# The order of ScalarE's and VectorE's steps in a convolution and 7-product matrix kernel

## The chip, the cores and the metric

The kernel runs on one core of a Trainium2 chip. The metric is the device time of one launch in microseconds (us); the time before is the median of three runs.

## The reference

The input x is (32 images, 64 channels, 1024 positions) in float32. What is computed, cut to its core:

```python
# cond: grouped convolution, 4 groups, 9 taps, padding 4, and a shift per image and channel
y = lax.conv_general_dilated(x, weight, (1,), [(4, 4)], feature_group_count=4)   # (32, 64, 1024)
y = y + einsum('nd,od->no', cond_128, c_weight)[:, :, None] + bias[None, :, None]
# ffn: a product over the positions with a matrix of signs
w = kernel.astype(x.dtype) * 2.0 - 1.0                                           # (1024, 1024)
out = x + scale * einsum('bsi,if->bsf', y, w)
```

## The kernel before

**Tiling.** Two images (2 x 64 channels = 128 rows) make a pair; the 16 pairs are taken two at a time, as 8 "doubles" d = 0 to 7, each with a pair r = 0 and a pair r = 1. For each pair the input (`x_nat`, 128 x 1024) is first copied by position modulo 8 into `x_phase` (`to_phases`, ScalarE, L442), then rearranged by eight DMAs from `x_phase` into `x_blk`, so that 128 partitions hold 8 positions x 16 channels (`to_blocks`, the sync engine's queue SP, L231). The convolution is then a small matmul of the blocks with a Toeplitz matrix of the taps.

**Convolution.** For d = 0 and 1 it is direct (`conv`, 16 matmuls for half a pair). From d = 2 it is a fast form with three matmul groups for each pair (`fast_conv`, L808, 24 matmul instructions for a pair, in the order m = 1, 0, 2). Its inputs are `dif` (two subtractions on GpSimd for each pair, `differences`, L401) and `odd` (one copy on ScalarE for each pair, `odd_blocks`, L454). Both read `x_blk` and both wait for its DMAs. In the profile the buffers of r = 0 are called `set` and those of r = 1 `w_bytes`, in whose bytes they lie. VectorE makes the convolution's output from PSUM in three instructions for each pair (`fast_y`, L596, L601, L603); the matmul group m = 1 of the next pair waits for the first of them (`mid_ok`). `to_parity` then sends the output by eight DMAs for a double, issued from ScalarE's queue (L464), to `y_sum`.

**Product.** The product over the 1024 positions is done with the seven products P1 to P7 of a Strassen-Winograd scheme for each double. The left operands are A11, A12, A22 (parts of `y_sum`) and S1 to S4 (sums made by `combine` on VectorE, L622; S1 = A21 + A22, S2 = S1 - A11, S3 = A11 - A21, S4 = A12 - S2). The right operands are sign matrices B and their sums T. Each left operand is split into a rounded high part (`high_part`, a cast on ScalarE, L485, into `hi`) and the remainder (`low_part`, a subtraction on VectorE, L632, into `lo`). "A" stands for A11 and A12 together, "S12" for S1 and S2, "S34" for S3 and S4. A product is 4 matmuls with `hi` and then 4 with `lo` (`product`, L827). VectorE adds the PSUM results to `x_nat` (`sum_up`, L643), by the names C11_P2, C11_P1, C12_A, C22_C, C22_A, C12_C, C21_A, in this order through a double. C21_A of double d is done at the start of step d + 1, and P1 of d + 1 waits for it.

**Order of the work.** Every engine runs a list written out by hand, strictly in order, and semaphores tie the lists together. A step d (1 to 7) is: TensorE takes P2(d), P1(d), fast_conv(d+1) for r = 0 and 1, P6, P5, P7, P3, P4. VectorE takes C21_A(d-1), S3(d), low S12(d), S4(d), C11_P2, C11_P1, fast_y(d+1, 0), low A22(d), fast_y(d+1, 1), in step 1 also `last_signs` (the sign sums T4, two instructions), C12_A, low S34, C22_C, C22_A, low A(d+1), S1(d+1), C12_C, S2(d+1). ScalarE takes high A22(d), odd(d+1, 0), high S34(d), odd(d+1, 1), the phases of d + 2 for both pairs, the parity DMAs of d + 1, high A(d+1), high S12(d+1). GpSimd runs the differences of (d+1, 0) and (d+1, 1), the second only after S4(d) is done. SP issues the blocks of (d+2, 0) when that pair's phases are written, a load, the blocks of (d+2, 1), a load, and the stores of d.

Steps with d up to 5 have phases and blocks of d + 2; steps with d up to 6 have a convolution of d + 1. The wait that ScalarE makes for blocks is this one:

```python
def wait_blocks(eng, d, r, h):              # for d > 0
    eng.wait_ge(blk_in[r][h], 16 * GROUPS * d)
```

Of the kernel before, what the change touches and what calls it, by code (L numbers as in the profile page):

```python
# [37 lines left out]
KH = B // 2  # L38
# [51 lines left out]
def conv_product_kernel(nc, x, cond, bias, weight, c_weight, w_bool, scale, shift_dram, out):  # L90
# [4 lines left out]
    with ctx:  # L95
# [6 lines left out]
        def sem(name):  # L102
            return ctx.enter_context(nc.semaphore(name))
# [84 lines left out]
        s_ok = {k: sem(f"ok_{k}") for k in s_sum}  # L188
# [9 lines left out]
        def runs(d, ahead):  # L198

            return d + ahead // 2 < DOUBLES  # L200
# [4 lines left out]
        def order(d, r):  # L205

            return 2 * (d - 2) + r
# [26 lines left out]
        def first_blocks(eng, of, r):  # L234

            eng.wait_ge(phase_ok[r], B)
            for h in range(2):
                for a in FIRST_BLOCKS[of, h]:
                    to_block(eng, r, a, blk_first[r][of, h])
# [120 lines left out]
        @block.gpsimd  # L360
        def _(pool):
            pool.dma_start(bias_rows[:, :], bias.to_broadcast([N, C])).then_inc(bias_in, 16)

            nc.gpsimd.memset(ident[:, :], 0.0).then_inc(ident_zero, 1)
            pool.wait_ge(ident_zero, 1)
            nc.gpsimd.affine_select(out=ident[:, :], in_=ident[:, :], compare_op=ALU.not_equal, fill=1.0,
                                    base=0, pattern=[[-1, C]], channel_multiplier=1).then_inc(ident_ok, 1)
            nc.gpsimd.memset(ones[:, :], 1.0).then_inc(ones_ok, 1)
            nc.gpsimd.memset(x_nat[:, :, 0:PAD], 0.0).then_inc(pads_ok, 1)
            nc.gpsimd.memset(x_nat[:, :, PAD + L:PAD + L + PAD], 0.0).then_inc(pads_ok, 1)  # L370
            pool.dma_start(scale_col[:, :], scale.to_broadcast([P, 1])).then_inc(scale_in, 16)
            first_blocks(pool, "POOL", 0)
            first_blocks(pool, "POOL", 1)
            shift_by_image = shift_dram.rearrange("a (i j o) -> (a i) j o", i=2, j=PAIRS)
            pool.wait_ge(shift_ok, 1)
            pool.dma_start(shift_by_image.rearrange("i j o -> j i o"), shift_rows[:, :]).then_inc(shift_out, 16)
            pool.wait_ge(x_first[2], 16)
            for h in range(2):
                wait_blocks(pool, 0, 0, h)
            nc.gpsimd.tensor_copy(x_phase[0][:, :, 0:M + 1],  # L380
                                  x_nat[:, 2, :].rearrange("r (m q) -> r q m", q=B)).then_inc(phase_ok[0], B)
            pool.wait_ge(shift_out, 16)
            for i in range(2):
                pool.dma_start(shift[i * K:(i + 1) * K].rearrange("p j o -> p (j o)"),
                               shift_by_image[i:i + 1].rearrange("i j o -> i (j o)").to_broadcast([K, PAIRS * C])
                               ).then_inc(shift_in, 16)

            def differences(d, r):

                if d > 2:  # L390
                    pool.wait_ge(m_done[0], order(d - 1, r) + 1)
                    pool.wait_ge(m_done[2], order(d - 1, r) + 1)
                elif r == 1:
                    for k in ("B11", "B12", "B21", "B22", "T3"):
                        pool.wait_ge(sign_ok[k], KH)
                for h in range(2):
                    wait_blocks(pool, d, r, h)
                if r == 1:
                    pool.wait_ge(s_ok["S4"], d - 1)
                for e in range(2):  # L400
                    nc.gpsimd.tensor_tensor(dif[r][:, e], x_blk[r][:, :, e:e + M:2], x_blk[r][:, :, e + 1:e + 1 + M:2][:, :, 0:K],  # L401
                                            ALU.subtract).then_inc(dif_ok[r], 1)

            for d in range(2, DOUBLES):
                for r in range(2):
                    differences(d, r)

        @block.scalar
        def _(act):
# [35 lines left out]
            def odd_blocks(d, r):  # L445

                if d > 2:
                    act.wait_ge(m_done[1], order(d - 1, r) + 1)
                elif r == 1:
                    for k in ("B11", "B12", "B21", "B22", "T3"):  # L450
                        act.wait_ge(sign_ok[k], KH)
                for h in range(2):
                    wait_blocks(act, d, r, h)
                nc.scalar.copy(odd[r], x_blk[r][:, :, 1:1 + M:2]).then_inc(odd_ok[r], 1)  # L454

            def to_parity(d, r):

                act.wait_ge(lo_ok["A" if r == 0 else "A22"], d - 1)
                for k in (("S2", "S3", "S4") if r == 0 else ("S1", "S3")):
                    act.wait_ge(s_ok[k], d - 1)  # L460
                for p, made in ((0, y_even_ok), (1, y_odd_ok)):
                    act.wait_ge(made, order(d, r) + 1)
                    for i in range(2):
                        act.dma_start(y_sum[r][p::2, i], y_two[r][i * K:(i + 1) * K, p]).then_inc(y_in[r], 16)  # L464
# [6 lines left out]
            def high_part(k, d):  # L471

                if k in ("S12", "S34"):
                    for part in SPLITS[k]:
                        act.wait_ge(s_ok[part], d)
                elif d == 1:
                    act.wait_ge(y_ok, 12 if k == "A" else 16)
                else:
                    act.wait_ge(y_in[0 if k == "A" else 1], 16 * 4 * (d - 1))
                if d > 1:  # L480
                    for part in SPLITS[k]:
                        act.wait_ge(done[PRODUCT_OF[part]], d - 1)
                else:
                    act.wait_ge(plain_done, {"A": 6, "S12": 1, "S34": 8, "A22": 4}[k])
                nc.scalar.copy(parts(hi_all, k), group(k)).then_inc(hi_ok[k], 1)  # L485

            def step(d):
                high_part("A22", d)
                if runs(d, 2) and d > 1:
                    odd_blocks(d + 1, 0)  # L490
                high_part("S34", d)
                if runs(d, 2):
                    odd_blocks(d + 1, 1)
                if runs(d, 4):
                    to_phases(d + 2, 0)
                    to_phases(d + 2, 1)
                if runs(d, 2):
                    to_parity(d + 1, 0)
                    to_parity(d + 1, 1)
                    high_part("A", d + 1)  # L500
                    high_part("S12", d + 1)

# [24 lines left out]
        def _(dve):  # L527
# [96 lines left out]
            def low_part(k, d):  # L624

                dve.wait_ge(hi_ok[k], d)
                if d > 1:
                    for part in SPLITS[k]:
                        dve.wait_ge(done[PRODUCT_OF[part]], d - 1)
                else:  # L630
                    dve.wait_ge(plain_done, {"A": 6, "S12": 1, "S34": 8, "A22": 4}[k])
                nc.vector.tensor_tensor(parts(lo_all, k), group(k), parts(hi_all, k).bitcast(F32), ALU.subtract  # L632
                                        ).then_inc(lo_ok[k], 1)
# [35 lines left out]
            def first_double():  # L669
# [35 lines left out]
                    combine(k, 1)  # L705
                plain_sum("E")
                low_part("S12", 1)

            def last_signs():

                dve.wait_ge(sign_ok["B21"], KH)
                dve.wait_ge(plain_done, len(PLAIN))
                for u in (slice(0, KH // 2), slice(KH // 2, KH)):
                    sign_sums("T4", plain("B21", u), ALU.subtract, plain("T2", u), u)

            def step(d):
                if d > 1:
                    sum_up("C21_A", d - 1)
                    combine("S3", d)
                    low_part("S12", d)  # L720
                    combine("S4", d)
                sum_up("C11_P2", d)
                sum_up("C11_P1", d)
                if runs(d, 2):
                    fast_y(d + 1, 0)
                low_part("A22", d)
                if runs(d, 2):
                    fast_y(d + 1, 1)
                if d == 1:
                    last_signs()  # L730
                sum_up("C12_A", d)
                low_part("S34", d)
                sum_up("C22_C", d)
                sum_up("C22_A", d)
                if last(d):
                    finish_last(d)
                else:
                    low_part("A", d + 1)
                    combine("S1", d + 1)
                    sum_up("C12_C", d)  # L740
                    combine("S2", d + 1)
# [158 lines left out]
```

## Time and profile before

| what | us |
|---|---|
| median of 3 runs | 176.22 (176.02 to 176.41) |
| the profiled execution's own time | 176.22 |
| its span in the profile | 174.3 |
| TensorE matmul busy | 165.2 (95%) |
| TensorE weight load busy | 138.0 (79%) |
| VectorE busy | 137.8 (79%) |
| ScalarE busy | 71.8 (41%) |
| GpSimd busy | 37.0 (21%) |

The profile shows one execution. The span runs from the first to the last instruction; the time holds 1.92 us more, around it. A busy share is an average over the whole span, and an engine with a small share can still stand in the way if its list is held by one wait. PE is TensorE's matmuls, PEld its weight loads, DVE VectorE, ACT ScalarE, POOL GpSimd, SPq and ACTq the queues of the sync engine and of ScalarE that issue DMAs.

### The profile page before, as it was taken

How to read it: one execution, taken by the hardware profiler on the slowest of the kernel's cores; microseconds unless marked ns; L12 is line 12 of the kernel's file. 1: busy time of each engine (PE TensorE's matmuls, PEld its weight loads, DVE VectorE, ACT ScalarE, POOL GpSimd, SP SyncE). 2: the span in 40 equal slices, each digit the busy share in tenths (PEclk: the TensorE clock that was granted, in tenths of full speed). 3: DMA queues.
4: the chain of work that ended last, by engine and by line, in shares of the span. 5: the costliest groups of instructions: out<-in, count | busy, mean ns of one | idle time of the engine just before them, and what ended most of it. 6: DMA issues, size and time to landing. Idle time of an engine off the chain costs nothing.

```text
span 174.3 us, 2764 instructions
## 1 busy us (share of the span) xinstructions
PE 165.2 (95%) x914; PEld 138.0 (79%) x914; DVE 137.8 (79%) x180; ACT 71.8 (41%) x68; POOL 37.0 (21%) x43
## 2 busy tenths in 40 slices
PE   7699999999999989999999999999999999997991
PEld 2287988988887769988798889887998899885881
DVE  4643673996999899859997799679977998599651
ACT  3210898451691218820691259223862260214000
POOL 4230420004140244007130244014400540000000
PEclk9999999999999999999999999999999999999999
DMA  5576778787798977498877889896988575505006
GB/s 200 137 146 205 304 156 195 145 204 175 111 337 251 258 178 293 101 253 214 207 251 166 252 143 331 243 257 112 285 248 226 88 264 113 127 25 219 0 0 241
DMA packets 27485, 33.38 MB, mean 191 GB/s; under 512 B 3536, under 2 KB 19856, under 8 KB 27472
## 3 DMA queue, kind: packets, MB, share of 16 engines
q1 hardware_dynamic: 22176, 25.63, 54.2%
q10 hardware_dynamic: 4912, 6.78, 14.3%
q0 software_dynamic: 384, 0.81, 2.2%
q8 instruction: 7, 0.11, 0.3%
q14 instruction: 6, 0.05, 0.1%
HBM read 10.06 MB, written 8.40 MB: 106 GB/s over the span
## 4 chain that ended last, share of the span: by engine, by line
PE 74%; DVE 7%; DMA 7%; ACTq 3%; SPq 3%; issue 3%; ACT 0%; DVEq 0%
PE ps_A L827 23%; PE ps_conv L808 15%; PE ps_C L827 12%; PE ps_conv L785 9%; PE ps_B L827 4%; DMA taps_nat<-weight 3%; SPq L231 3%; DVE sums L622 3%; DVE lo L632 3%; DMA x_nat<-x 2%; PE ps_B L844 2%; PE ps_A L844 2%; PE ps_C L844 2%; ACTq L464 2%; DMA y_sum<-y_two 2%
## 5 line engine op out<-in xcount | busy, mean ns | idle before, releaser
L485 ACT CAST hi<-sums 128x1024 fp32r<-128x1024 f32 x14 | 14.7, 1050 | 45.1 <-DVE sums L622 33.9
L643 DVE SCALAR_TENSOR_TENSOR x_nat<-ps_A,scale_col,x_nat 128x512 f32<-128x512 f32 x27 | 20.2, 748 | 15.4 <-PE ps_A L827 14.7
L401 POOL TENSOR_TENSOR set<-x_blk 128x512 f32<-128x512 f32 x12 | 16.8, 1416 | 69.4 <-DMA x_blk<-x_phase 69.4
L442 ACT COPY x_phase<-x_nat 128x1032 f32<-128x1032 f32 x13 | 27.2, 2133 | 1.8 <-DMA x_nat<-x 1.8
L827 PE MATMUL ps_A<-sign_T,hi 128*128 128x512 f32 x80 | 22.5, 403 | 1.2 <-DVE x_nat L643 1.1
L485 ACT CAST hi<-y_sum 128x1024 fp32r<-128x1024 f32 (+1 forms) x14 | 11.7, 833 | 26.5 <-DMA y_sum<-y_two 19.1
L827 PE MATMUL ps_A<-sign_T,lo 128*128 128x512 f32 x80 | 21.9, 395 | 0.0
L827 PEld LDWEIGHTS ps_A<-sign_T,hi 128*128 128x128 f32 x80 | 14.5, 189 | 4.8 <-issue 2.0
L827 PEld LDWEIGHTS ps_A<-sign_T,lo 128*128 128x128 f32 x80 | 15.0, 189 | 3.8 <-DVE lo L632 0.3
L808 PEld LDWEIGHTS ps_conv<-toeplitz,set 128*128 128x128 f32 x144 | 16.9, 192 | 0.9 <-issue 0.4
L808 PE MATMUL ps_conv<-toeplitz,w_bytes 128*128 128x128 f32 x144 | 17.2, 276 | 0.4 <-DVE y_two L596 0.4
L785 PEld LDWEIGHTS ps_conv<-toeplitz,x_blk 128*128 128x128 f32 x128 | 16.3, 207 | 1.3 <-issue 0.8
L808 PE MATMUL ps_conv<-toeplitz,set 128*128 128x128 f32 x144 | 17.1, 275 | 0.0
L401 POOL TENSOR_TENSOR w_bytes<-x_blk 128x512 f32<-128x512 f32 x12 | 12.3, 1047 | 22.6 <-DVE sums L622 15.3
L808 PEld LDWEIGHTS ps_conv<-toeplitz,w_bytes 128*128 128x128 f32 x144 | 16.6, 192 | 0.6 <-DVE y_two L596 0.6
L632 DVE TENSOR_TENSOR lo<-sums,hi 128x1024 fp32r<-128x1024 f32 x14 | 17.0, 1213 | 0.0
L785 PE MATMUL ps_conv<-toeplitz,x_blk 128*128 128x128 f32 x128 | 16.4, 291 | 0.0
L632 DVE TENSOR_TENSOR lo<-y_sum,hi 128x1024 fp32r<-128x1024 f32 (+1 forms) x14 | 14.1, 1007 | 0.0
L622 DVE TENSOR_TENSOR sums<-y_sum 128x512 f32<-128x512 f32 x14 | 13.1, 939 | 0.1
L643 DVE SCALAR_TENSOR_TENSOR x_nat<-ps_C,scale_col,x_nat 128x512 f32<-128x512 f32 x14 | 10.4, 746 | 0.4 <-PE ps_C L827 0.4
L601 DVE TENSOR_TENSOR y_two<-ps_conv,y_two 128x512 f32<-128x512 f32 x12 | 8.3, 692 | 0.7 <-DVE y_two L596 0.3
L827 PE MATMUL ps_A<-sign_B,hi 128*128 128x512 f32 x28 | 7.8, 401 | 0.8 <-DVE x_nat L643 0.7
(108 smaller groups left out, 236.9 us busy)
## 6 DMA issues: line engine op xcount, KB each, us to landing
x_nat<-x SPq DMA_DIRECT2D x16, 512.0 KB, 4.3
out<-x_nat SPq DMA_DIRECT2D x15, 512.0 KB, 4.8
x_blk<-x_phase SPq DMA_DIRECT2D x118, 64.5 KB, 3.0
y_sum<-y_two ACTq DMA_DIRECT2D x48, 128.0 KB, 3.3
w_bytes<-w_bool SPq DMA_DIRECT2D x2, 512.0 KB, 6.7
shift<-shift_dram POOLq DMA_DIRECT2D x2, 256.0 KB, 4.2
x_blk<-x_phase ACTq DMA_DIRECT2D x6, 64.5 KB, 3.8
x_blk<-x_phase POOLq DMA_DIRECT2D x4, 64.5 KB, 3.0
```

The costliest lines, as they stand in the source:

```text
L231: eng.dma_start(x_blk[r][:, 2 * g + i, 0:M + 1], x_phase[r][a * CG:(a + 1) * CG, :, 0:M + 1]).then_inc(landed, 16)
L401: nc.gpsimd.tensor_tensor(dif[r][:, e], x_blk[r][:, :, e:e + M:2], x_blk[r][:, :, e + 1:e + 1 + M:2][:, :, 0:K], ALU.subtract).then_inc(di ...
L442: nc.scalar.copy(x_phase[r][:, :, 0:M + 1], line(d, r, 0, PAD + L + PAD).rearrange("r (m q) -> r q m", q=B)).then_inc(phase_ok[r], B)
L485: nc.scalar.copy(parts(hi_all, k), group(k)).then_inc(hi_ok[k], 1)
L601: nc.vector.tensor_tensor(even, ps_conv[:, 0], uneven, ALU.add).then_inc(y_even_ok, 1)
L622: nc.vector.tensor_tensor(operand(k), operand(left), operand(right), op).then_inc(s_ok[k], 1)
L632: nc.vector.tensor_tensor(parts(lo_all, k), group(k), parts(hi_all, k).bitcast(F32), ALU.subtract).then_inc(lo_ok[k], 1)
L643: nc.vector.scalar_tensor_tensor(there, bank[b], scale2_col[:, :], there, ALU.mult, ALU.add).then_inc(summed[k], 1)
L785: now = nc.tensor.matmul(ps_conv[:, i, g].rearrange("m u o -> m (u o)"), x_blk[r][:, 2 * g + i, s:s + M], toeplitz[:, s, g].rearrange("r u ...
L808: now = nc.tensor.matmul(ps_conv[:, m, g].rearrange("m u o -> m (u o)"), of.rearrange("r b k -> r (b k)"), toeplitz[:, taps, g].rearrange( ...
L827: now = nc.tensor.matmul(dest, part[of][:, u, :], signs[SIGNS_OF[k]][:, KH - 1 - u, c:c + dest.shape[-1]], start=start and u == 0 and part ...
L844: now = nc.tensor.matmul(bank[b], part[of][:, u, :], signs[k][:, KH - 1 - u, :], start=opens and u == 0 and part is hi, stop=not opens and ...
```

## The change

It has four parts. GpSimd's differences of r = 1 no longer wait for S4(d). ScalarE takes high S34(d) and odd(d+1, 1) ahead of high A22(d), and the copy odd for r = 0 moves from the start of step d + 1 to step d: it stands as odd(d+2, 0) behind the parity DMAs of d + 1 and ahead of high A(d+1) and high S12(d+1). On VectorE low S12(d) moves from between S3 and S4 to behind C11_P1. And the sign sums T4, which stood in step 1 behind fast_y(2, 1), stand at the end of `first_double`, ahead of C11_P2(1).

```diff
@@ differences (GpSimd)
                 for h in range(2):
                     wait_blocks(pool, d, r, h)
-                if r == 1:
-                    pool.wait_ge(s_ok["S4"], d - 1)
                 for e in range(2):
                     nc.gpsimd.tensor_tensor(dif[r][:, e], ...
@@ step (ScalarE)
             def step(d):
-                high_part("A22", d)
-                if runs(d, 2) and d > 1:
-                    odd_blocks(d + 1, 0)
                 high_part("S34", d)
                 if runs(d, 2):
                     odd_blocks(d + 1, 1)
+                high_part("A22", d)
                 if runs(d, 4):
                     to_phases(d + 2, 0)
                     to_phases(d + 2, 1)
                 if runs(d, 2):
                     to_parity(d + 1, 0)
                     to_parity(d + 1, 1)
+                if runs(d, 4):
+                    odd_blocks(d + 2, 0)
+                if runs(d, 2):
                     high_part("A", d + 1)
                     high_part("S12", d + 1)
@@ first_double and step (VectorE)
                 low_part("S12", 1)
-
-            def last_signs():
-
                 dve.wait_ge(sign_ok["B21"], KH)
                 dve.wait_ge(plain_done, len(PLAIN))
-                for u in (slice(0, KH // 2), slice(KH // 2, KH)):
+                for u in (LOW, HIGH):
                     sign_sums("T4", plain("B21", u), ALU.subtract, plain("T2", u), u)
 
             def step(d):
                 if d > 1:
                     sum_up("C21_A", d - 1)
                     combine("S3", d)
-                    low_part("S12", d)
                     combine("S4", d)
                 sum_up("C11_P2", d)
                 sum_up("C11_P1", d)
+                if d > 1:
+                    low_part("S12", d)
                 if runs(d, 2):
                     fast_y(d + 1, 0)
                 low_part("A22", d)
                 if runs(d, 2):
                     fast_y(d + 1, 1)
-                if d == 1:
-                    last_signs()
                 sum_up("C12_A", d)
```

## Rows read from the trace of the kernel before

**Rows 1.** Busy time by stretch: us, busy us of each engine, granted clock, DMA.

```profile
84.08:102.53 18.45, 18.45 (x104) 15.98 (x105) 15.99 (x23) 9.51 (x10) 4.72 (x4) 1.00 0.82 221
```

**Rows 2.** The waits: engine, line, releaser, us in total, times, longest.

```profile
ACT hi L485 <- DMA y_sum<-y_two: 19.1, 5, 6.3
...
PE ps_A L827 <- DVE x_nat L643: 1.8, 2, 1.1
```

**Rows 3.** The chain that ended last: start us, us, engine and line; one step.

```profile
86.18 5.36 PE ps_conv L808 x48
91.53 1.86 PE ps_A L827 x8
```

**Rows 4.** Timeline of ScalarE in step 3: start us, us, line, operation, idle before.

```profile
84.30 0.61 ACT L485 CAST hi<-y_sum 128x512 fp32r<-128x512 f32 x1
...
86.34 1.05 ACT L485 CAST hi<-sums 128x1024 fp32r<-128x1024 f32 x1 [0.85 <-issue]
87.30 0.68 ACT L454 COPY w_bytes<-x_blk 128x512 f32<-128x512 f32 x1
87.88 2.11 ACT L442 COPY x_phase<-x_nat 128x1032 f32<-128x1032 f32 x1
...
96.21 1.05 ACT L485 CAST hi<-y_sum 128x1024 fp32r<-128x1024 f32 x1 [4.18 <-issue]
```

**Rows 5.** Timeline of SP's queue and of GpSimd, the blocks of double 5.

```profile
90.08 7.17 SPq L231 DMA_DIRECT2D x_blk<-x_phase  x8
...
99.33 2.66 POOL L401 TENSOR_TENSOR set<-x_blk 128x512 f32<-128x512 f32 x2 [10.84 <-DMA x_blk<-x_phase]
...
105.14 2.05 POOL L401 TENSOR_TENSOR w_bytes<-x_blk 128x512 f32<-128x512 f32 x2 [3.14 <-DMA x_blk<-x_phase]
```

**Rows 6.** Timeline of VectorE, end of step 3, start of step 4.

```profile
97.82 1.21 DVE L632 TENSOR_TENSOR lo<-y_sum,hi 128x1024 fp32r<-128x1024 f32 x1
...
98.95 0.68 DVE L622 TENSOR_TENSOR sums<-y_sum 128x512 f32<-128x512 f32 x1
...
99.55 0.74 DVE L643 SCALAR_TENSOR_TENSOR x_nat<-ps_C,scale_col,x_nat 128x512 f32<-128x512 f32 x1
...
100.21 0.87 DVE L622 TENSOR_TENSOR sums<-sums,y_sum 128x512 f32<-128x512 f32 x1
...
101.00 0.74 DVE L643 SCALAR_TENSOR_TENSOR x_nat<-ps_A,scale_col,x_nat 128x512 f32<-128x512 f32 x1
```

**Rows 7.** Timeline, steps 1 and 5: phase copies and first differences; P1 of double 6.

```profile
48.94 2.10 ACT L442 COPY x_phase<-x_nat 128x1032 f32<-128x1032 f32 x1
...
59.74 3.04 POOL L401 TENSOR_TENSOR set<-x_blk 128x512 f32<-128x512 f32 x2 [9.20 <-DMA x_blk<-x_phase]
...
124.93 2.13 ACT L442 COPY x_phase<-x_nat 128x1032 f32<-128x1032 f32 x1
...
136.87 2.50 POOL L401 TENSOR_TENSOR set<-x_blk 128x512 f32<-128x512 f32 x2 [10.93 <-DMA x_blk<-x_phase]
...
139.59 1.08 PE L827 MATMUL ps_A<-sign_B,hi 128*128 128x512 f32 x4
```

**Rows 8.** Timeline of VectorE while GpSimd runs: low A(2) and S1(3).

```profile
59.84 2.03 DVE L632 TENSOR_TENSOR lo<-y_sum,hi 128x1024 fp32r<-128x1024 f32 x1
...
80.27 1.53 DVE L622 TENSOR_TENSOR sums<-y_sum 128x512 f32<-128x512 f32 x1
```

**Rows 9.** Timeline of step 1: odd (2, 1), differences, fast_y, convolution of (2, 1), T4.

```profile
48.34 0.70 ACT L454 COPY w_bytes<-x_blk 128x512 f32<-128x512 f32 x1 [0.31 <-DMA x_blk<-x_phase]
...
48.49 2.05 POOL L401 TENSOR_TENSOR w_bytes<-x_blk 128x512 f32<-128x512 f32 x2 [4.17 <-DMA x_blk<-x_phase]
...
49.30 0.68 DVE L596 TENSOR_TENSOR y_two<-ps_conv,shift 128x512 f32<-128x512 f32 x1
...
50.04 2.94 PE L808 MATMUL ps_conv<-toeplitz,w_bytes 128*128 128x128 f32 x24 [0.41 <-DVE y_two L596]
...
53.74 2.35 DVE L560 TENSOR_TENSOR sign_T<-sign_B,sign_T 128x1024 fp32r<-128x1024 f32 x2
```

## The prediction

> **What bounds the kernel now.** I read the busy times by stretch first. In a middle step TensorE's matmuls are busy in 18.45 of 18.45 us, at the full granted clock, while VectorE has 15.99 us of work and ScalarE 9.51 [rows 1]. So TensorE is the bound from step to step, and anything that is to gain must close one of its gaps. The waits say how much is there: behind the start, P1 and P6 waited 1.8 us in all for a PSUM sum of VectorE [rows 2], and the convolution of (2, 1) waited 0.41 us for `fast_y` [rows 9]. The chain of waits agrees: it is nearly only TensorE, 5.36 us of convolution and products of 1.86 us each [rows 3]. Then the timelines of the engines that feed it, where the question is how much room each edit's new place has. ScalarE reaches high A(4) at 96.21 us [rows 4], but the blocks of (5, 0), which it does not need for that, land only when GpSimd starts on them, at 99.33 us [rows 5]. That pair of numbers decides this case.
>
> **The removed GpSimd wait.** The differences of r = 1 now start when their blocks land. In step 3 they already did, at 105.14 us, 5.8 us behind those of r = 0 [rows 5]. They cost TensorE nothing, as its matmul groups of r = 1 come later. But the wait kept them off the time of S3 and S4, which have two SBUF inputs. The rows show what such a meeting costs: low A(2) took 2.03 us beside GpSimd against 1.21 alone, S1(3) 1.53 against 0.68 alone [rows 8, 6]. So 0 to 0.85 for each instruction met.
>
> The Trainium skill ("SBUF — State Buffer", section "Who interferes with whom") goes further: a VectorE instruction with two SBUF inputs and a GpSimd instruction that reads SBUF take the shared interface exclusively, the loser waiting for the whole instruction of the other. By that S3 or S4 could lose about 2 us where I take 0.8, and the sum below would come to about 194.5. The rows show delays of 0.82 and 0.85 us, which is less than either, so the sum keeps to them.
>
> **ScalarE's list: the part that sets the sum.** High S34 ahead of A22 is harmless: high A22(d) takes 0.61 us [rows 4] and its reader, low A22, stands behind `fast_y` on VectorE. But odd(d+2, 0) now stands ahead of high A(d+1), and odd waits for the blocks of (d+2, 0), issued by SP only after the phase copy of the same step. Behind it in ScalarE's list stand high A(d+1) and high S12(d+1); for high A waits VectorE's low A(d+1), and behind low A in VectorE's list stand S1, C12_C, S2 and C21_A; for C21_A waits P1(d+1). It is queueing behind an early wait, once in each of steps 1 to 5.
>
> Call T the start of the phase copy of (d+2, 0) and L the landing of its blocks. L - T was 10.8 us in step 1, 11.45 in step 3 and 11.94 in step 5 [rows 7, 4, 5], three of five such spans. Of it about 2.2 is the copy, 7.2 the eight issues and the rest the last transfer [rows 4, 5]. Nothing in the change shortens this; I take 11.2. Then from L on:
> - odd 0.68 and high A 1.05 [rows 4]: 1.73.
> - low A to S1 1.13, S1 to C12_C 0.60, C12_C to S2 0.66, S2 to C21_A 0.79, all start to start [rows 6]: 3.18. C21_A therefore starts at L + 4.9, ends at L + 5.65, and P1(d+1) starts some 0.15 later.
> - C21_A to S3 0.67, S3 and S4 0.68 each, priced like S1, as low S12 no longer stands between them [rows 6]: 2.03, so S4 ends at L + 6.94.
> - high S34 0.07 later, 0.96 to the next start, odd(d+1, 1) 0.58, high A22 0.55 (start to start, 0.61 long) [rows 4]: 2.16. Here the next T stands: L + 9.1.
>
> To this comes what the differences take from VectorE. Those of (d+2, 0) start at L and take 2.1 us undisturbed, so they meet low A (from L + 1.73) a little: 0.4. Those of (d+2, 1) start near L + 5.8, on top of S3 and S4: 0.8, from bounds of 0 and 1.7. The new loop takes 11.2 + 9.1 + 1.2 = **21.5 us** for a step, against 18.45 us. TensorE's own work fits inside and is no longer the bound: it runs with about 3 us of pauses per step, before the low half of P2 and before P1.
>
> **VectorE's list in step 1.** T4 takes 2.35 us [rows 9] and moves ahead of C11_P2(1) and so ahead of fast_y(2, 0), which started at 49.30. GpSimd's two differences run at 48.49 us [rows 9] on top of it; T4 has two SBUF inputs, so up to 2 x 0.8 more. fast_y(2, 0) moves to about 53.2 and the convolution of (2, 1) from 50.04 to about 53.9 (the wait that was 0.41 us becomes 4). Half of 5.36 and six products of 1.86 [rows 3] later P1(2) starts, near 67.7. In return the sums of step 1 no longer stand behind T4, which frees TensorE about 0.5 us later in that step; the loop eats it.
>
> ScalarE in step 1: odd(2, 1) still starts at 48.34 on its blocks [rows 9]; with high A22 behind it, T1 = 48.34 + 0.58 + 0.55 = 49.5 (before 48.94). L1 = 60.3. From L1 the loop would give T2 = 70.4; from the convolution that T4 made late (P4(1) done near 65.9, then C21_A, S3, S4 and the rest) it gives 71.0. I take 70.7. That is, the T4 move costs little on top, because the step waits for the blocks anyway.
>
> **VectorE's list in later steps.** Low S12 behind C11_P1 moves fast_y(d+1, 0) later. Up to step 5 that lies beside the loop's slack. In step 6, with no blocks to wait for, the order before was full without a gap, and C11_P1 must wait for P1's end before low S12 may run; with a meeting with the differences of (7, 1) the convolution of (7, 1) waits 0.1 to 1.5 us. I take 0.5. In step 7 S4 and low S12 change places around C11_P2 and C11_P1: P6 starts 0.1 earlier, its low half no earlier. Nothing.
>
> **The sum.** T5 = 70.7 + 3 x 21.5 = 135.2 (before 124.93 [rows 7]). P1(6) starts at T5 + 11.2 + 5.8 + 0.4 = 152.6, against 139.59 before [rows 7]: 13.0 us later. What follows P1(6) has neither phases nor the moved odd copy and is TensorE's own pace; with the 0.5 of step 6 the span of 174.3 becomes 187.8. The profiled execution took 1.92 us more than its span, and its time is the median, 176.22. So 187.8 + 1.9 = **189.7 us**, 7.6% slower.
>
> The ends: with L - T at 10.8 and no meeting at all the loop takes 19.9, T5 is 129.7, P1(6) 146.3 and the time about 183. With 11.94, and 2.4 for meetings, it takes 23.4, P1(6) comes at 160 and the time is 197.5.
>
> **The rivals.**
> - *The blocks land sooner.* SP's eight issues took 7.2 us, while eight later ones took less, as the y DMAs are issued from ScalarE at the same time. If in the stretched step the two no longer overlap, L - T shrinks by up to 2 us: loop 19.2 to 19.5, P1(6) near 143.5, time 178 to 182. Against it: y is ready at the same place relative to T, since both hang on S4.
> - *The odd copy's wait is covered, only T4 costs.* That would need blocks landing within what VectorE's slack behind high A allows. High A ended at 97.26 and low A started at 97.82 [rows 4, 6]: 0.56 us of slack there; the landing was 3.1 us too late for it. If it held, the time would be 176.2 + 3.9 - 0.5 = 179.6.
> - *Faster.* The same cover, and T4 off VectorE's list without delaying fast_y (if the sums of step 1 were waiting for something else). Then S4 earlier by 1.2 us in each step and C12_A(1) earlier by 2.35 close the waits of rows 2: at most 1.8 us, so 174.4. It decides from the point where blocks land no later than about 0.5 us behind high A's old start; none of the rows is near.
> - *The clock.* With pauses in TensorE in each step, the granted clock, 1.00 in rows 1, could fall from 2.4 to 1.2 GHz. The convolution and P1 would take 14.4 in place of 7.2 us, TensorE's chain from P1 to P4 would end some 24 us after P1's start, C21_A would wait for it, and the loop would come to about 24: time near 199. The skill ("TensorE: Matmul & The Clock Gate", the section on the clock gate) warns that long idle gaps take the clock down. Against it: the longest single pause in the loop is about 2 us, and 1 us pauses before left the clock alone.
>
> **How the numbers follow.** Forecast with the loop of 21 to 23 us: 0.72. Blocks sooner: 0.14. Covered, T4 only: 0.04. Faster or equal: 0.04. Clock: 0.06. The range is 181 to 196: it reaches into the first rival and leaves out the others and the far end of the meetings. A difference of 0.2% is about what a measurement of this kernel can tell from none: faster by more than that 0.03, within it 0.01, slower 0.96.
>
> **What would show it.** High A(2) to high A(6) start right behind an odd copy of `set`, some 0.7 us after GpSimd's first difference of that step, and are no longer released by the y DMA. From phase copy to phase copy 21 to 22.5 us. P1 waits for the sum C21_A about 2 us in each of steps 2 to 6. The convolution of (2, 1) waits some 4 us. S3 or S4 takes more than 1 us beside the differences of r = 1. I am wrong if high A starts before the blocks land, or if the steps stay under 19.5 us.

## The result, and the profile after

The changed kernel takes 191.25 us (median of 4 runs, 189.34 to 194.82) against 176.12 us; the ratio is 1.078 (95% interval 1.072 to 1.085). The ratio leaves out the three slow ones among the seven runs of the changed kernel, at 193.1 to 194.8 us with a mean granted clock of 0.95 to 0.96, so it lies below the quotient of the two medians; what made them slow, no run here shows. In microseconds it is 13.8 (0.078 x 176.1), and differences between kernels below are worked out from such ratios. The profiled execution took 189.35 us with a span of 187.5 us, against 174.3 us before.

TensorE was busy in 95% of the span and is now busy in 90%; VectorE went from 79% to 74%. The matmul instructions are the same 914; what came on top is mostly waits, and 2.6 us in one group of matmuls (below). The waits of the changed kernel, with engine, line, releaser, total, times and longest (ScalarE's line numbers moved by two, VectorE's by one, TensorE's by five):

```profile
ACT set L452 <- DMA x_blk<-x_phase: 27.8, 4, 7.4
...
ACT hi L483 <- DMA y_sum<-y_two: 7.0, 1, 7.0
...
PE ps_A L822 <- DVE x_nat L642: 6.1, 5, 1.4
PE ps_conv L803 <- DVE y_two L595: 5.4, 4, 3.5
```

The first line did not exist before: the odd copy of r = 0 now waits for the blocks, in steps 2 to 5. In step 1 it did not: there ScalarE issued the y DMAs until 60.60 us, and the copy started at 60.72, 0.9 us behind the landing at 59.79. The wait of high A for the y DMAs [rows 2] went from 19.1 to 7.0 us, as high A stands behind the odd copy. The two last lines are TensorE's waits. Of the 6.1 us, 5.2 stand ahead of P1 in steps 3 to 6, and 0.9 ahead of P6 in step 7, where 1.06 us stood before. Of the 5.4 us ahead of convolutions 3.5 belong to step 1.

The same on ScalarE's timeline in step 3 (start us, us), which answers to [rows 4]:

```profile
94.15 2.09 ACT L440 COPY x_phase<-x_nat 128x1032 f32<-128x1032 f32 x1
...
105.26 0.67 ACT L452 COPY set<-x_blk 128x512 f32<-128x512 f32 x1 [7.00 <-DMA x_blk<-x_phase]
105.83 1.05 ACT L483 CAST hi<-y_sum 128x1024 fp32r<-128x1024 f32 x1
110.40 1.05 ACT L483 CAST hi<-sums 128x1024 fp32r<-128x1024 f32 x1 [3.52 <-issue]
113.11 1.05 ACT L483 CAST hi<-sums 128x1024 fp32r<-128x1024 f32 x1 [1.67 <-DVE sums L621]
114.06 0.68 ACT L452 COPY w_bytes<-x_blk 128x512 f32<-128x512 f32 x1
114.64 0.61 ACT L483 CAST hi<-y_sum 128x512 fp32r<-128x512 f32 x1
115.16 2.08 ACT L440 COPY x_phase<-x_nat 128x1032 f32<-128x1032 f32 x1
```

From the start of the phase copy (T) to the landing of its blocks it takes 11.1 us. High A runs right behind the odd copy. Then a chain through VectorE leads to high S34 and to the next T, which stands 9.9 us behind the landing. VectorE, GpSimd and TensorE in the same stretch, which answer to [rows 5, 6, 8]:

```profile
105.31 2.06 POOL L399 TENSOR_TENSOR set<-x_blk 128x512 f32<-128x512 f32 x2 [13.83 <-DMA x_blk<-x_phase]
106.91 1.55 DVE L631 TENSOR_TENSOR lo<-y_sum,hi 128x1024 fp32r<-128x1024 f32 x1 [2.26 <-ACT hi L483]
...
110.25 0.73 DVE L642 SCALAR_TENSOR_TENSOR x_nat<-ps_A,scale_col,x_nat 128x512 f32<-128x512 f32 x1
110.91 0.67 DVE L621 TENSOR_TENSOR sums<-y_sum 128x512 f32<-128x512 f32 x1
111.51 1.52 DVE L621 TENSOR_TENSOR sums<-y_sum,sums 128x512 f32<-128x512 f32 x1
...
110.90 3.04 POOL L399 TENSOR_TENSOR w_bytes<-x_blk 128x512 f32<-128x512 f32 x2 [3.53 <-DMA x_blk<-x_phase]
...
111.13 1.16 PE L822 MATMUL ps_A<-sign_B,hi 128*128 128x512 f32 x4 [1.41 <-DVE x_nat L642]
```

Low A (1.55 in place of 1.21) and S4 (1.52 in place of 0.68) are the two that met GpSimd. C21_A ends at 110.98, and P1(4) starts at 111.13.

A second loss stands in step 1. TensorE there waited 3.54 us for `fast_y` (0.41 before, [rows 9]), and then ran its 24 matmuls in 5.49 us in place of 2.94. The timeline row and the stretch (us, busy of PE, PEld, DVE, ACT, POOL, granted clock, DMA):

```profile
53.22 5.49 PE L803 MATMUL ps_conv<-toeplitz,w_bytes 128*128 128x128 f32 x24 [3.54 <-DVE y_two L595]
...
53.20:58.30 5.10, 5.08 (x24) 5.09 (x25) 3.26 (x5) 0.46 (x1) 0.00 (x0) 0.50 0.84 175
```

The granted clock was 0.50 there, the lower of the two levels.

### The profile page after: what moved, and what is told of

Read it like the earlier page. It is cut to its first block and busy times, and to the rows that moved or that the text cites. A ratio compares the mean times of both kernels' runs of the same rounds, so it can differ in the third digit from the quotient of the medians.

```text
span 187.5 us, 2763 instructions
## 1 busy us (share of the span) xinstructions
PE 168.9 (90%) x914; PEld 140.9 (75%) x914; DVE 139.2 (74%) x180; ACT 71.4 (38%) x68; POOL 37.6 (20%) x43
## 5 line engine op out<-in xcount | busy, mean ns | idle before, releaser
L483 ACT CAST hi<-sums 128x1024 fp32r<-128x1024 f32 x14 | 14.7, 1049 | 38.9 <-DVE sums L621 19.8
L399 POOL TENSOR_TENSOR set<-x_blk 128x512 f32<-128x512 f32 x12 | 12.8, 1088 | 79.2 <-DMA x_blk<-x_phase 79.2
L803 PE MATMUL ps_conv<-toeplitz,w_bytes 128*128 128x128 f32 x144 | 20.2, 304 | 5.4 <-DVE y_two L595 5.4
L803 PEld LDWEIGHTS ps_conv<-toeplitz,w_bytes 128*128 128x128 f32 x144 | 19.0, 215 | 6.3 <-DVE y_two L595 6.1
L399 POOL TENSOR_TENSOR w_bytes<-x_blk 128x512 f32<-128x512 f32 x12 | 16.8, 1422 | 22.3 <-DMA x_blk<-x_phase 22.3
L631 DVE TENSOR_TENSOR lo<-y_sum,hi 128x1024 fp32r<-128x1024 f32 (+1 forms) x14 | 14.6, 1044 | 7.8 <-ACT hi L483 7.8
L452 ACT COPY set<-x_blk 128x512 f32<-128x512 f32 x6 | 4.0, 666 | 34.8 <-DMA x_blk<-x_phase 27.8
L621 DVE TENSOR_TENSOR sums<-y_sum 128x512 f32<-128x512 f32 x14 | 10.9, 776 | 0.1
```

The source lines that it names most:

```text
L621: nc.vector.tensor_tensor(operand(k), operand(left), operand(right), op).then_inc(s_ok[k], 1)
L803: now = nc.tensor.matmul(ps_conv[:, m, g].rearrange("m u o -> m (u o)"), of.rearrange("r b k -> r (b k)"), toeplitz[:, taps, g].rearrange( ...
```

## The experiments

The "odd wait" is the odd copy's wait for its blocks ahead of high A.

**e1: the kernel before with the odd copy moved alone.**

```diff
-                if runs(d, 2) and d > 1:
-                    odd_blocks(d + 1, 0)
...
                     to_parity(d + 1, 1)
+                if runs(d, 4):
+                    odd_blocks(d + 2, 0)
+                if runs(d, 2):
                     high_part("A", d + 1)
```

> The kernel before with one edit: the odd copy of (d+2, 0) moved ahead of high A(d+1). Theory 1 (queueing): high A(2) to high A(6) start right behind that copy, about 0.6 us after the blocks land. T to T takes about 21.2 us (10.8 to 11.5 to the landing, 9.1 behind it, 1.1 for low S12, which still stands ahead of S4), P1(6) starts near 150, the time is 185 to 188. Rival (T4 and TensorE's clock made the loss, the odd wait lies in slack): at most 180.

Measured: 182.9 us, ratio 1.038 (1.033 to 1.043): 6.7 us slower. Below the forecast 185 to 188, and above the rival's 180. ScalarE in step 3, and S4 and the differences of r = 1 behind it:

```profile
89.52 2.12 ACT L442 COPY x_phase<-x_nat 128x1032 f32<-128x1032 f32 x1
...
100.20 0.67 ACT L454 COPY set<-x_blk 128x512 f32<-128x512 f32 x1 [6.52 <-DMA x_blk<-x_phase]
...
107.58 0.68 DVE L623 TENSOR_TENSOR sums<-y_sum,sums 128x512 f32<-128x512 f32 x1
...
108.42 2.06 POOL L401 TENSOR_TENSOR w_bytes<-x_blk 128x512 f32<-128x512 f32 x2 [6.11 <-DVE sums L623]
...
109.86 2.13 ACT L442 COPY x_phase<-x_nat 128x1032 f32<-128x1032 f32 x1
```

The mechanism is there in each step, T to T 20.9, 19.9, 20.3 and 20.0 us. But a step is up to 1.3 us shorter than the 21.2 I had. From the landing to the next T it takes 9.7 us: GpSimd still waits for S4, so S4 meets nobody and takes 0.68 us. And from T to the landing it takes 10.2 to 11.2.

**e3 and e4: T4 early alone, and with TensorE kept busy in the pause.** e4's extra matmuls write zeros to a free bank and are not used.

```diff
                 low_part("S12", 1)
+                dve.wait_ge(sign_ok["B21"], KH)
+                dve.wait_ge(plain_done, len(PLAIN))
+                for u in (LOW, HIGH):
+                    sign_sums("T4", plain("B21", u), ALU.subtract, plain("T2", u), u)
...
-                if d == 1:
-                    last_signs()
@@ e4 only, TensorE, step 1
                     fast_conv(d + 1, 0)
+                    if d == 1:
+                        pe.wait_ge(plain_summed["C"], 1)
+                        for _ in range(15):
+                            nc.tensor.matmul(bank["C"], warm[:, 0:P], warm[:, :], start=True, stop=True)
                     fast_conv(d + 1, 1)
```

> The kernel before with T4 made ahead of C11_P2(1), nothing else. Theory 1: TensorE waits some 3.5 us ahead of the convolution of (2, 1), that convolution takes 5.4 us in place of 2.7 at the lower clock, P1(2) starts 4.5 us later than before, and as the later steps have no loop to hide it the whole time is 4 to 5 us longer: 180.7. Rival (the loss of step 1 is made good by slack in later steps): under 178.

> As the run before it (T4 ahead of C11_P2(1)), with 15 matmuls of zeros (128 x 128 by 512) into the free bank C between the convolutions of (2, 0) and (2, 1), where TensorE otherwise waits; their result is not used. Theory 1 (the clock fell because of the pause): the convolution of (2, 1) takes 2.7 us again with a granted clock of 1.00, and the time is about 2.4 us shorter than that of T4 alone: 178.3. Rival (those matmuls are slow for another reason, such as fast_y reading PSUM beside them): no shorter than T4 alone.

Measured: e3 180.6 us, ratio 1.021 (1.013 to 1.030), as expected. e4 179.6 us, ratio 1.022 (1.015 to 1.028), where 178.3 was expected. The convolution of (2, 1) and the stretch behind its start, e3:

```profile
53.22 4.27 PE L803 MATMUL ps_conv<-toeplitz,w_bytes 128*128 128x128 f32 x24 [3.54 <-DVE y_two L596]
...
53.20:56.00 2.80, 2.78 (x19) 2.79 (x19) 2.60 (x5) 0.00 (x0) 0.00 (x0) 0.75 0.79 140
```

and e4:

```profile
53.48 2.94 PE L803 MATMUL ps_conv<-toeplitz,w_bytes 128*128 128x128 f32 x24 [0.28 <-DVE y_two L596]
...
53.20:56.00 2.80, 2.52 (x22) 2.53 (x23) 2.73 (x6) 0.06 (x1) 0.00 (x0) 1.00 0.75 122
```

With the pause filled the clock stays at 1.00 and the matmuls take their usual time. So the pause took the clock down. What was lost differs between the executions: 1.3 us in e3's profile, 2.6 in the changed kernel's. The mean granted clock of a whole run says little about it: one run of e3 at 1.00 took 178.4 us two at 0.98 to 0.99 took 180.6 and one at 0.96 took 181.8, but all four runs of e4, with the pause filled, read 0.98. The times of e3 and e4 do not differ by more than their intervals, so what the filled pause is worth is shown by the traces alone: P1(2) started at 67.49 us in e4 and at 68.76 in e3.

**e2, e9 and e5: the changed kernel less the odd wait, less the T4 move, and with the pause filled.**

```diff
@@ e2 (ScalarE)
-                if runs(d, 4):
-                    odd_blocks(d + 2, 0)
-                if runs(d, 2):
                     high_part("A", d + 1)
                     high_part("S12", d + 1)
+                if runs(d, 4):
+                    odd_blocks(d + 2, 0)
@@ e9 (VectorE)
                     fast_y(d + 1, 1)
+                if d == 1:
+                    last_signs()
@@ e5 (TensorE): the 15 matmuls of e4
```

> The changed kernel with the odd copy put behind high A(d+1) and high S12(d+1), all else as changed. Theory 1: the loop through the block landing is gone, steps 2 to 5 take 18.4 to 18.8 us again, and what is left is the late P1(2) of step 1 (69.9 against 65.4) and about 1 us in step 6: 180.5 to 182. Rival (the odd wait is covered): 187 to 189.

> The changed kernel with T4 back behind fast_y(2, 1) in step 1. Theory 1: no pause and no lower clock at the convolution of (2, 1); P1(2) starts near 66, T2 comes 2.5 to 3 us earlier than in the changed kernel (69.6 to 70), the later steps are as long as there: 186 to 187. If the changed kernel's spread of 189 to 195 came from the clock falling in that pause, the spread here is under 1.5 us. Rival (T4's move costs nothing beside the loop, as my sum had it with 0.3 to 0.6 us): 188.5 or more.

> The changed kernel with 15 matmuls of zeros into bank C between the convolutions of (2, 0) and (2, 1), their result not used. Theory 1 (the clock that fell in the pause of step 1 costs 1.3 to 2.6 us, and since the block wait of step 1 had 2 to 3 us of room behind T4 it comes through whole): convolution of (2, 1) at 2.7 us, P1(2) near 67.5 in place of 69.9, time 187 to 189 where the changed kernel took 191.25 (189.3 to 194.8), with less spread. Rival (it is swallowed by the wait for the blocks): no difference beyond the spread.

Measured: e2 183.6 us, ratio 1.042 (1.034 to 1.050); e9 188.7, 1.067 (1.062 to 1.071); e5 189.9, 1.079 (1.074 to 1.085).

e2 gives back 6.4 us of the 13.8 (1.078 less 1.042): about half is the odd wait. But 183.6 is above the forecast, and there the others are more than T4 alone (180.6). Two steps of e2 took 19.8 and 19.5 us from P1 to P1, and P1 waited in them (0.86 and 0.69 us) though no odd copy stood in the way. This opened the question that e7 answers.

e9 gives back 2.0 us (1.078 less 1.067; the two intervals allow 0.6 to 3.4), less than the 3 that T2 was to gain. Its 188.7 lies above the forecast, 186 to 187, and among the times of the rival. Its runs lie between 187.2 and 190.9 us, 3.8 apart where the forecast had under 1.5, so it is not shown that the pause of step 1 makes the spread of the changed kernel. P1(2) starts at 66.01 in place of 69.87, but the steps behind it took 20.6, 21.2, 21.5 and 21.9 us in its profile against 20.1, 21.2, 20.7 and 19.9 in the changed kernel's. The last of them ends in a pause of TensorE behind which the clock fell, though the pause is shorter than that of step 1:

```profile
151.18 2.04 PE L827 MATMUL ps_A<-sign_B,hi 128*128 128x512 f32 x4 [2.07 <-DVE x_nat L642]
...
151.10:153.30 2.20, 2.12 (x5) 1.76 (x6) 1.99 (x3) 1.19 (x2) 0.18 (x1) 0.50 0.68 277
```

P1(6) waited 2.07 us, the granted clock behind it was 0.50, and its first four matmuls took 2.04 us in place of 1.16. e5 has the ratio of the changed kernel though its P1(2) came at 67.88: the rival of that run holds. In both, a part or all of what step 1 no longer loses is lost behind it, and no run shows why.

**e6, e7 and e10: no wait for S4, low S12 late, and both**, each in the kernel before.

```diff
@@ e6, e10 (GpSimd)
-                if r == 1:
-                    pool.wait_ge(s_ok["S4"], d - 1)
@@ e7, e10 (VectorE)
                     combine("S3", d)
-                    low_part("S12", d)
                     combine("S4", d)
                 sum_up("C11_P2", d)
                 sum_up("C11_P1", d)
+                if d > 1:
+                    low_part("S12", d)
```

> The kernel before without GpSimd's wait for S4(d). Theory 1 (it is nearly free alone): the differences of r = 1 start up to 2 us earlier in steps 2 and 4 and meet low S12 or S4, which then take up to 0.85 us longer; VectorE has 0.3 us of room ahead of fast_y, so 0 to 1 us in all: 176.7 where before gives 176.2. Rival (meetings of GpSimd and VectorE are the dear part of the change): 179 or more.

> The kernel before with low S12(d) behind C11_P1. Theory 1: C11_P1 must wait for P1's end, so fast_y(d+1, 0) starts about 0.35 us later, the convolution of (d+1, 1) waits about 0.1 us a step, and the y DMAs go out 0.35 us later; in one or two steps S1 then waits for them and P1 with it: 177 to 178. Rival (it only fills VectorE's idle time): 176.2, as before.

> The kernel before with both: low S12(d) behind C11_P1 and no wait of GpSimd for S4(d). Theory 1: the two add up, with 0.5 to 1.5 us more where the differences of r = 1 meet low S12 or S4: 177.5 to 179.5, and together with T4's 4 us the 183.6 of the changed kernel with the odd copy put back. Rival (nothing beyond T4 in that kernel): 176.5.

Measured: e6 177.6 us, ratio 1.010 (1.006 to 1.014), 0.9 us above the forecast, well under its rival. e7 **183.0 us**, 1.040 (1.036 to 1.044), where I had 177 to 178: the largest single cost of all edits, from moving one instruction of 1.2 us. e10 180.3, 1.025 (1.021 to 1.029), above the forecast of 177.5 to 179.5: the two do not add, it is less than e7 alone. In step 3 of e7, SP's queue, ScalarE's queue and VectorE:

```profile
90.31 5.70 SPq L231 DMA_DIRECT2D x_blk<-x_phase  x8
96.05 0.59 SPq L295 DMA_DIRECT2D x_nat<-x  x1
...
91.05 6.01 ACTq L464 DMA_DIRECT2D y_sum<-y_two  x8
...
99.51 1.22 DVE L632 TENSOR_TENSOR lo<-y_sum,hi 128x1024 fp32r<-128x1024 f32 x1
102.89 0.69 DVE L622 TENSOR_TENSOR sums<-y_sum 128x512 f32<-128x512 f32 x1 [2.17 <-issue]
```

S1(4) waits 2.17 us. The chain of waits of this kernel goes there through the last y DMA (start us, us, what):

```profile
96.27 4.45 DMA y_sum<-y_two
100.73 2.17 issue
```

It was issued at 96.27, behind the load of x (512 KB) at 96.05. The 4.45 us reach only to the end of low A, from where S1 stood idle; the trace has the last landing of this DMA at 102.81, 0.08 us ahead of S1. In the kernel before, the y issues ended at 96.09, the load was issued behind them at 97.29, and the last landing came at 98.62. In e7 the order is turned: S4 is early by the length of low S12, so the phases, the blocks and the load are; `fast_y` is late, so y is. Step 5, which has no such load, had no wait for S1. The order of the two is so far read from rows; e11 and e13 change it. In e2, S1 waited for the landing of y in two steps as well, 1.4 us in all.

**e11 and e13: late y or early blocks.** e11 is e7 with `fast_y(d+1, 0)` ahead of low S12. e13 is e11 with the load behind the second group of blocks.

```diff
@@ e11, e13 (VectorE)
-                if d > 1:
-                    low_part("S12", d)
                 if runs(d, 2):
                     fast_y(d + 1, 0)
+                if d > 1:
+                    low_part("S12", d)
@@ e13 (SP)
                     to_blocks(d + 2, 0)
-                    load(d + 3, 0, x_in[0]) if runs(d, 6) else None
                     to_blocks(d + 2, 1)
+                    load(d + 3, 0, x_in[0]) if runs(d, 6) else None
```

> Low S12(d) late as in the run that moved it alone (183.0), but behind fast_y(d+1, 0) in place of ahead of it; S4 is early as there. In that run the first y DMA went out 0.7 us behind the first block DMA of the step, in the kernel before 0.9 us ahead of it, and S1 then waited for the last y DMA. Theory A (fast_y and with it the y DMAs came too late): the y DMAs go out ahead of the blocks again, S1 waits for nothing, and the time is 175 to 177. Theory B (S4 is early, so the phase copies and the blocks come early and take the DMA engines before y, whatever fast_y does): 180 or more.

> The run with low S12 behind fast_y(d+1, 0) (179.0), with one more edit: SP issues the load of x for (d+3, 0), 512 KB, behind the blocks of (d+2, 1) in place of between the two groups of blocks. In the runs so far S1 started 5.7 to 5.8 us after the end of the last y issue wherever that issue stood behind this load, and waited for it; where the y issue came first, or in step 5, which has no load, it did not wait. Theory C (the last y DMA queues behind the 512 KB load): S1 waits in no step, steps 2 and 4 take 18.4 to 18.8 us in place of 19.8, and the time is 175.5 to 176.5. Theory B (the early block DMAs themselves delay y): S1 still waits 2 us in two steps, 178.5 to 179.5.

Measured: e11 179.0 us, 1.014 (1.008 to 1.020), between its theories; the profiled execution took 180.14. S1 waited 2.1 us in steps 2 and 4 and not in step 3. Step 2 of e11:

```profile
76.44 0.66 SPq L295 DMA_DIRECT2D x_nat<-x  x1
...
71.40 6.00 ACTq L464 DMA_DIRECT2D y_sum<-y_two  x7
...
83.18 0.69 DVE L622 TENSOR_TENSOR sums<-y_sum 128x512 f32<-128x512 f32 x1 [2.11 <-issue]
```

The y issues ended at 77.40, so the last began behind the load at 76.44; S1 came 5.8 us after that end. In step 3, where the load came at 97.00 and the last y issue began about 0.4 us ahead of it, S1 came 3.6 us after the end, without a wait. e13, 177.2 us, 1.007 (1.003 to 1.010), step 2:

```profile
70.03 10.66 SPq L231 DMA_DIRECT2D x_blk<-x_phase  x15
80.73 1.06 SPq L295 DMA_DIRECT2D x_nat<-x  x2
...
69.84 5.74 ACTq L464 DMA_DIRECT2D y_sum<-y_two  x7
...
79.26 1.54 DVE L622 TENSOR_TENSOR sums<-y_sum 128x512 f32<-128x512 f32 x1
```

S1 waits no more in steps 2 to 5, and steps 2, 3 and 4 take 18.7 us each. So in e11 the load ahead of the last y DMA made the late landing. In e7 low S12 brought the load ahead of it, by making the load early and y late. The time lies 0.7 us above the forecast of 175.5 to 176.5, and is not better than before. The intervals of e11 and e13 overlap, so the times alone would not carry this; the rows do. Of the 7.0 us of e7, 4.6 are already gone in e11, where only `fast_y` and with it y come earlier; the load was not moved in e7 itself.

**e8: C21_A ahead of S2** in the kernel before, in the three steps in which P1 waited for it. The edit moves `sum_up("C21_A", d)` to the place ahead of `combine("S2", d + 1)` for d = 1, 2, 4.

> The kernel before with C21_A ahead of S2 on VectorE in the three steps in which P1 waited for it (0.85, 0.23 and 0.22 us). P1 then starts up to 0.6 us earlier in step 2 and 0.2 in steps 3 and 5: 175.3 to 175.7 if nothing else is late, 176.0 or more if S2's reader (high S12, P6) or fast_y takes the wait over.

Measured: 176.9 us, ratio 1.006 (1.003 to 1.009): slightly slower, not faster. P1(2) starts without a wait, but the convolution behind it now waits for ScalarE's odd copy:

```profile
65.47 2.92 PE L812 MATMUL ps_conv<-toeplitz,set 128*128 128x128 f32 x24 [0.22 <-ACT set L455]
```

The odd copy stands behind high S12, which waits for the S2 that the edit put back. The profiled execution was the fastest of the twelve (175.36 us). In it 1.0 us is gained from P1(1) to P1(2) and 1.4 us lost from there to P1(7), so these waits of 0.2 us are a part of the cause and the rest stays open. No version here beats the kernel before.

## Why the prediction was right, and where it was not

The time, 189.7 us with a range of 181 to 196, was met: 191.25. The cause with the largest share was the one named: odd(d+2, 0) waits for its blocks and holds high A (27.8 us of waits in steps 2 to 5, 6.4 us of the time by e2, 6.7 by e1). In step 1, which the prediction counted in, it did not wait for them. And the sum came out so near by luck, because steps of it erred in opposite directions.

- *T to L, 11.2 us:* measured 10.2 (step 1), 11.5, 11.1, 10.8, 10.8. Right.
- *L to P1, 6.2 us:* 5.9 in step 3. The wait of P1 for C21_A, forecast at about 2 us in each of steps 2 to 6, was 1.0 to 1.4 us in steps 3 to 6; P1(2) did not wait, as TensorE itself was late.
- *L to the next T, 9.1 + 1.2 for meetings:* 10.1, 9.9 and 9.1 behind the landings of steps 2, 3 and 4. Near in the first two, too dear in the third, step 4, in which the differences of r = 1 started at 132.24, 0.07 us behind the start of S4, which kept its 0.68 us. The steps from T2 on took 21.6, 21.0 and 19.8 us where I had 21.5: 2.1 us too many in the sum.
- *S3 or S4 over 1 us beside the differences:* S4(4) 1.52, a loss of 0.84 us. The size I took for a meeting was right. But the 2 us that I worked out from the rule of exclusive use were worked out wrongly: they charge S4 with both subtractions of the GpSimd row. If the loser waits for one whole instruction, it loses at most the 1.04 us that one of them takes alone. The 0.84 us lie within that, and the two subtractions also lost time, 1.58 and 1.50 us long. So this row does not speak against the rule.
- *The T4 move, priced at almost nothing: this step failed.* The pause was as sized (3.5 us; the convolution started at 53.2, forecast 53.9). But I took 2.7 us for the convolution behind it, and it took 5.1 to 5.5 at the lower clock; P1(2) came at 69.9, not 67.7, and T2 at 72.6, not 70.7. I had the clock as a rival for the loop, where its price was 199 us, and argued from the loop's pauses of 2 us that it would not fall. In the changed kernel's profile it did not, with pauses of 1.0 to 1.4 us ahead of P1. But in e9, which has the same loop, it fell behind a pause of 2.07 us, so that argument was not safe either. I did not ask it of the pause of near 4 us that I had just worked out for step 1. T4 cost 2.0 us in this kernel (e9) and 3.7 alone (e3); what the lower clock alone cost the whole time is not shown, as e5 has the ratio of the changed kernel.
- *Low S12, "beside the loop's slack": it fits the profile here, but the cover was not priced.* Alone it costs 7.0 us (e7), by a way I did not see, the order of the y DMAs and the load of x. In the changed kernel S1 comes so late behind the blocks that it waited for y in no step; no run took this edit alone out of the changed kernel. With the odd copy put right, a part seems to show: S1 waits for y in two steps of e2. An edit costed at nothing needs the price without its cover, and this one would have been the dearest.
- *Step 6, 0.5 us:* what follows P1(6) took 35.8 us against 34.7 before, 1.1 us; the convolution of (7, 1) waited 0.80.
- *The removed wait, which I had cost TensorE nothing outside the loop:* 1.7 us alone (e6).

In all T2 was 1.9 us later than forecast, the three loops were 2.1 us shorter and the way from T5 to P1(6) 0.7 us shorter, so P1(6) came 0.9 us earlier; behind it 0.6 us were added. The span was 187.5 against 187.8. The median of the times, 191.25, lies 1.9 us above that profiled execution.

The single costs, 6.7 (odd copy), 3.7 (T4), 7.0 (low S12) and 1.7 (the wait), add up to 19.1 us; together they cost 13.8. That fits edits that spend the same slack. What stays open: why the later steps of one kernel take 19.8 us in one profile and up to 22.0 in another (e5), and the last 1 us of e13, whose profiled execution (176.23 us) was no longer than those of the kernel before.

## What to carry to other kernels

Before an instruction with a wait is moved ahead in a list that runs in order, compare the time at which its wait ends with the time at which the next ones ran before: here 99.3 against 96.2 us told of the loss, and following the chain until it closes on itself gave the length of a step. When a pause of some microseconds comes out of a sum for TensorE, ask at that place, not only in the main loop, what the clock does behind it. And where two queues have transfers under way at the same time, write down which transfer is issued first before and after: an instruction moved by 1 us can put a 512 KB load ahead of the 128 KB that the next step waits for.

## What the runs showed of the hardware

- One pause of 3.54 us took TensorE's granted clock from 1.00 to 0.50 for the next 5 us (24 matmuls of 128 columns in 5.49 us, 2.94 before) in one execution, and to a mean of 0.75 over 2.8 us in another kernel with the same pause. With the pause filled by matmuls it stayed at 1.00. In e9 a pause of 2.07 us ahead of P1(6) was followed by 0.50 as well. The pauses of about 1.4 us ahead of P1, one in most steps, left it at 1.00. The Trainium skill ("TensorE: Matmul & The Clock Gate", section "Part 1: The HAM clock gate") says that an engine that has been idle is put back to the lower clock, 1.2 GHz, and released by activity. The pauses of 3.54 and 2.07 us agree with it.
- A y DMA of 128 KB issued 0.2 to 0.5 us behind a 512 KB load on another queue landed so late that its reader came 5.7 to 5.8 us after the end of its issue in four steps (e7 steps 2 and 3, e11 steps 2 and 4). Issued 0.3 us ahead of the load the reader still waited and came after 4.4 us (e7 step 4); issued 0.4 us ahead it came after 3.6 us without a wait (e11 step 3).
- VectorE instructions with two SBUF inputs lost up to 0.86 us when they met GpSimd's subtractions (S4 1.52 and 1.54 us in place of 0.68, low A 1.55 in place of 1.21). C21_A, which reads PSUM and one SBUF input, lost nothing: C21_A(2) took 0.73 us, all of it beside the differences.
